# Last stage of a graph kernel: 64-row products in pairs, and the square root on ScalarE one period later

## The edit

The four products of the last stage that have only 64 useful rows are cut to 64 rows. `fc1` writes its hidden layer twice, to rows 0 to 63 and 64 to 127, and `fc2_s` and `fc2_vv` lie in rows 64 to 127 of the weights. `xs` (low rows) and `w_s` (high rows) are issued side by side, and so are `w_vs` and `w_vv`, both behind the second tile. The inverse root leaves GpSimd: ScalarE takes a square root behind `hid`, one period later than the power was taken, then a one-column Silu; VectorE takes the reciprocal, and its `shifted` part moves behind `outer`.

```diff
-    ("l1_xs", 128, 128), ("l1_xv", 96, 96), ("fc1", 128, 128), ("fc2_s", 128, 128),
-    ("fc2_vs", 128, 96), ("fc2_vv", 128, 96),
+    ("l1_xs", 64, 128), ("l1_xv", 96, 96), ("fc1", 128, 128), ("fc2_s", 64, 128),
+    ("fc2_vs", 64, 96), ("fc2_vv", 64, 96),
-HIGH = ("rbf_s", "rbf_vs")
+HIGH = ("rbf_s", "rbf_vs", "fc2_s", "fc2_vv")
...
-                    def root(i, u):
-                        pool.wait_ge(s4["q"], new(i, u))
-                        pool.tensor_tensor(r[u][:], q[u][:], half[:, 0:TG], ALU.pow).then_inc(s4["rstd"], 1)
-                        at(SUM, root)
...
                     def layer_1(i, u):
-                        pe.wait_ge(s4["Ts_sb"], new(i, u))
                         wait_before(pe, s4["m_vv"], i, u)
-                        job(3, W("l1_xs"), Ts[u][:], "xs_ps")
-                        pe.wait_ge(s4["Tv_sb"], new(i, u))
+                        for name in ("Ts_sb", "Tv_sb", "hid_sb"):
+                            pe.wait_ge(s4[name], new(i, u))
+                        job(3, W("l1_xs"), Ts[u][0:64, :], "xs_ps")
+                        job(1, W("fc2_s"), hid[u][64:128, :], "w_s")
                         job(0, W("l1_xv"), Tv[u][:], "xv_ps")
...
-                    def weights_vv(i, u):
+                    def weights_v(i, u):
                         pe.wait_ge(s4["q_s"], new(i, u))
-                        job(3, W("fc2_vv"), hid[u][:], "w_vv")
+                        job(2, W("fc2_vs"), hid[u][0:64, :], "w_vs")
+                        job(3, W("fc2_vv"), hid[u][64:128, :], "w_vv")
...
                         at(EDGE, layer_1)
-                        at(EDGE, weights_s)
                         at(NODE, tile, 0)
-                        at(EDGE, weights_vs)
                         at(NODE, tile, 1)
-                        at(EDGE, weights_vv)
+                        at(EDGE, weights_v)
...
+                    def root(i, u):
+                        act.wait_ge(s4["mv"], new(i, u))
+                        wait_old(act, s4["rstd"], i, u)
+                        nc.scalar.activation(q[u][:], mv[u][:, :, 1], ACT.Sqrt, bias=eps_col[:, 0:1]).then_inc(s4["q"], 1)
+                        wait_before(act, s4["silu"], i, u)
+                        nc.scalar.activation(silu_back[:], eps_col[:], ACT.Silu).then_inc(s4["silu"], 1)
...
                         at(EDGE, hidden)
+                        at(SCALE, root)
                         at(NODE, message)
...
                     def shifted(i, u):
+                        dve.wait_ge(s4["q"], new(i, u))
+                        v.reciprocal(r[u][:], q[u][:]).then_inc(s4["rstd"], 1)
                         dve.wait_ge(s4["rstd"], new(i, u))
...
-                        dve.wait_ge(s4["mv"], new(i, u))
-                        v.tensor_scalar(q[u][:], mv[u][:, :, 1], EPS, None, ALU.add).then_inc(s4["q"], 1)
...
                         at(SUM, add_self)
-                        at(SCALE, shifted)
                         at(EDGE, select)
                         at(SUM, residual)
                         at(NODE, outer)
+                        at(SCALE, shifted)
                         at(EDGE, spread)
```

More of the change, by code:

```diff
@@ L1404, in build @@
                       "q_s", "q_vs", "q_vv", "m_s", "m_vs", "m_vv", "msg_ps", "msgs_sb", "uy_sb", "msgv_sb", "tidx_f", "tgt", "sel_sb",
-                      "idx_ready", "agg_ps", "agg_sb", "o_sb", "gates_sb", "gv_ready", "u_ready", "bn", "mv", "q", "rstd", "shift",
+                      "idx_ready", "agg_ps", "agg_sb", "o_sb", "gates_sb", "gv_ready", "u_ready", "bn", "mv", "q", "silu", "rstd", "shift",
                       "out_ready", "prime"]
@@ L1434, in build @@
                 st, mv = two("st4", [P, TG, 6]), two("mv4", [P, TG, 2])
+                eps_col, silu_back = sb("eps_col", [P, 1]), sb("silu_back", [P, 1])
                 q, r, shift = two("q4", [P, TG]), two("r4", [P, TG]), two("shift4", [P, TG])
@@ L1765, in period @@
                         at(NODE, target)
+                    v.memset(eps_col[:], EPS)
                     v.memset(emb[0][:], 0.0)
@@ L1820, in pack_weights @@
         blk("l1_xv")[c::3, c::3] = g1("W1_v")
-        blk("fc2_vs")[:64, c::3] = g1("fc_w2")[:, 128:160]
-        blk("fc2_vv")[:64, c::3] = g1("fc_w2")[:, 160:192]
+        blk("fc2_vs")[:, c::3] = g1("fc_w2")[:, 128:160]
+        blk("fc2_vv")[:, c::3] = g1("fc_w2")[:, 160:192]
         blk("l1_vs")[c::3, c * 32:c * 32 + 32] = g1("W2_v")[64:96]
@@ L1832, in pack_weights @@
         blk("l1_xs")[:64, j::2] = g1("W1_s")
-        blk("fc2_s")[:64, 1 - j::2] = g1("fc_w2")[:, 64 * j:64 * j + 64]
+        blk("fc2_s")[:, 1 - j::2] = g1("fc_w2")[:, 64 * j:64 * j + 64]
         vec[64 * j:64 * j + 64, VCOL["gamma_s2"]] = g0("gamma_s")
@@ L1844, in pack_weights @@
     blk("proj_s1")[64:] = g0("Wps")
-    blk("fc1")[:8, :64] = g1("fc_w1")
+    for j in range(2):
+        blk("fc1")[:8, 64 * j:64 * j + 64] = g1("fc_w1")
+        vec[64 * j:64 * j + 64, VCOL["b_fc1"]] = g1("fc_b1")
     blk("l1_s")[1::2, 0:96] = g1("W2_s")[:64]
@@ L1849, in pack_weights @@
     blk("self_s")[:64] = g1("Wsc_s")
-    vec[:64, VCOL["b_fc1"]] = g1("fc_b1")
     vec[P - 1, VCOL["last_row"]] = 1.0
```

## What the kernel has to compute

```python
xs = s @ W1_s / np.sqrt(MUL0)                       # 64 x 64
xv = jnp.einsum('nmc,mk->nkc', v, W1_v) / np.sqrt(MUL1)
w = jax.nn.silu(edge_embed @ fc_w1 + fc_b1) @ fc_w2 + fc_b2      # 8 -> 64 -> 192
w_ss, w_sv, w_vs, w_vv = ...                        # 64, 64, 32, 32 columns of w
m0_a = w_ss * xs[src] * sh0[:, None]
m1_a = (w_sv * xs[src])[:, :, None] * sh1[:, None, :]
m1_b = w_vs[:, :, None] * xv[src] * sh0[:, None, None]
m0_b = w_vv * jnp.einsum('emc,ec->em', xv[src], sh1) / np.sqrt(3.0)
agg = jax.ops.segment_sum(msg, dst, num_segments=n) / np.sqrt(AVG_DEG)
...
feats = jnp.concatenate([silu(out_s[:, :64]), gated], axis=1)
x = _layernorm(x + (x + feats))                     # (u - mean) / sqrt(var + 1e-5), 160 columns
```

## The kernel as it stood

| what | value |
|---|---|
| median of three runs | 2498.77 us (2496.46 to 2502.05) |
| profiled execution, its own time | 2502.9 us |
| its span | 2501.1 us, granted clock of TensorE 0.959 |
| busy over the span | PE 2212.6, DVE 2032.1, POOL 1789.6, ACT 1404.6 us |
| last stage, 2140 to 2260 us (120 us) | PE 117.94, PEld 80.61, DVE 104.01, ACT 56.77, POOL 96.77 us busy; granted clock 1.00 |
| one period there: `sel` starts at | 2189.10 and again at 2201.25 us |
| `hid` (ACT) in that period | starts 2189.91, lasts 0.67 us |
| `r` by power on POOL (L1502), last stage | 1.05 us mean |
| POOL's gathers and scatters, last stage | 1.02 and 1.17 us mean, about 0.3 us of issue before each |

### One profiled run, no edit

One profiled execution on the slowest core, in us unless ns is written; L12 is line 12 of the kernel. 1 busy time (PEld: TensorE's weight loads), 2 busy tenths in 40 slices (PEclk: granted clock), 3 DMA queues, 4 the chain that ended last, 5 costly groups with the idle time before them and its releaser, 6 DMA issues. The chain is left out here.

```text
span 2501.1 us, 52479 instructions
## 1 busy us (share of the span) xinstructions
PE 2212.6 (88%) x12620; PEld 1572.0 (63%) x12620; DVE 2032.1 (81%) x6014; ACT 1404.6 (56%) x3163; POOL 1789.6 (72%) x1974
## 2 busy tenths in 40 slices
PE   0899999999999999999993699999959999999993
PEld 0566666666666666666662588888836666666662
DVE  1799997999999999988975688888728888888883
ACT  0666665666666666656651366667624444444442
POOL 2788887788888888877861266666646878888884
PEclk9999998999999999989986799999969999999997
DMA  5566565666666666655671467777646666666661
GB/s 170 171 198 191 185 197 152 181 196 187 197 186 184 188 194 187 189 173 179 182 159 48 127 214 223 228 231 231 209 139 165 174 174 178 182 185 188 190 198 42
DMA packets 277221, 448.54 MB, mean 179 GB/s; under 512 B 92514, under 2 KB 108456, under 8 KB 276946
## 3 DMA queue, kind: packets, MB, share of 16 engines
q1 hardware_dynamic: 199474, 309.42, 41.5%
q0 software_dynamic: 48896, 73.00, 11.8%
q10 hardware_dynamic: 28800, 65.55, 6.9%
HBM read 290.60 MB, written 171.76 MB: 185 GB/s over the span
## 5 line engine op out<-in xcount | busy, mean ns | idle before, releaser
L554 POOL DMA_INDIRECT xg<-in_x,sidx x208 | 220.2, 1059 | 114.2 <-issue 61.9
L1168 POOL DMA_INDIRECT x<-x1d,tidx x200 | 226.0, 1130 | 91.5 <-issue 71.0
L554 POOL DMA_INDIRECT xg<-in_x,didx x208 | 233.8, 1124 | 70.5 <-issue 70.5
L1509 POOL DMA_INDIRECT out_rows<-od,tidx x200 | 223.7, 1119 | 57.0 <-issue 56.7
L1496 POOL DMA_INDIRECT xg<-x,sidx x200 | 209.5, 1047 | 65.0 <-issue 59.8
L620 PE MATMUL banks<-rad,w_sb 64*96 64x512 f32 (+1 forms) x500 | 171.3, 644 | 55.3 <-DVE p_s L836 35.5
L766 ACT ACTIVATE x1n<-xn,shift,r 128x160 f32<-128x160 f32 x400 | 175.1, 511 | 39.0 <-ACT outn L798 32.7
L798 ACT ACTIVATE outn<-un,shift,r 128x160 f32<-128x160 f32 x400 | 174.7, 513 | 6.7 <-POOL shift L594 6.6
L1638 ACT ACTIVATE agg<-banks 128x192 f32<-128x192 f32 x200 | 66.3, 331 | 198.2 <-PE banks L1588 198.1
L697 PE MATMUL banks<-w_sb,Ts 128*128 128x96 f32 x800 | 160.1, 283 | 3.8 <-ACT Tv L781 1.8
L687 PEld LDWEIGHTS banks<-id_sb,x1n 128*128 128x128 f32 (+1 forms) x800 | 92.8, 135 | 105.9 <-issue 105.8
(11 more groups left out here) (237 smaller groups left out, 7135.3 us busy)
## 6 DMA issues: line engine op xcount, KB each, us to landing
ybc<-edge_rows SPq DMA_DIRECT2D x250, 192.0 KB
xn<-in_x SPq DMA_DIRECT2D x100, 320.0 KB, 4.8
x<-x1n ACTq DMA_DIRECT2D x100, 320.0 KB, 4.9
out_rows<-outn ACTq DMA_DIRECT2D x100, 320.0 KB, 2.4
ybc<-edge_rows SPq DMA_DIRECT2D x100, 256.0 KB
dline<-dst_line SPq DMA_DIRECT2D x100, 256.0 KB
self_rows<-selfo SPq DMA_DIRECT2D x50, 384.0 KB
selfo<-self_rows SPq DMA_DIRECT2D x50, 384.0 KB
```

Source lines behind the costliest of these rows:

```text
L554: pool.indirect_dma_start(out=xg[u][:, side * TG + t, :], out_offset=None, in_=x, in_offset=bass.IndirectOffsetOnAxis(ap=idx[:, t:t + 1], ...
L1168: pool.indirect_dma_start(out=x1, in_=x1d[u][:, t, :], in_offset=None, out_offset=bass.IndirectOffsetOnAxis(ap=tidx[u][:, t:t + 1], axis=0 ...
L1509: pool.indirect_dma_start(out=out, in_=od[u][:, t, :], in_offset=None, out_offset=bass.IndirectOffsetOnAxis(ap=tidx[u][:, t:t + 1], axis=0 ...
```

## Forecast, written ahead of the run

The prediction took TensorE and GpSimd to set the pace at 12.15 us per group; with the root the ring came to about 12.4 us, +0.25 to +0.4 per group, some +15 us over 50 groups: 2514 us, range 2468 to 2540.

## On the chip

Run time went up by 2.0%.

The changed kernel took 2550.56 us (median of four runs, 2544.12 to 2557.22), the kernel before 2499.92 us: a ratio of 1.0204, 95% interval 1.0175 to 1.0234. The forecast was 2514 us with 2540 as its upper end. It is slower, as forecast, but by 50.6 us and not by 15.

What follows compares the result with a forecast made beforehand.

Steps and rivals of the forecast that it cites:

- The root was priced at 3.0 us: ScalarE between hid and the copy of msg: two table loads of 1.283 us and two tiny functions of about 0.2 us.
- absorb 0.7 us of the delay: Ahead of the aggregate: VectorE was busy until 2193.54 before the change, which was to take up 0.7 us of the copy's delay.
- the sum over the section of the four tiles: Last tile to next last tile: late scaling adds some 0.45 us, paired weights return most, ring about 12.4 us.
- The way to the other side: Last stage: tiles return the whole weight pair, root hides more; ring about 11.5 us, 2468 us; faster by over 0.2%: 0.25.
- GpSimd's 10.9 us: GpSimd per group in the last stage: without the power, 1.05 us, and a gap of about 0.2, it could run at about 10.9 us.

## Afterwards

### Why the prediction was wrong

The main cause of the slowdown is the pair of ScalarE table loads (1.283 us each) that the square root brought into every group of the last stage, between hid (the Silu of the hidden layer) and the copy of msg. With Silu in place of the root, so that no table was loaded, and with all the rest of the change, the period fell from 12.91 to 11.83 us and the kernel took 0.9923 of the time before (0.9877 to 0.9969); with the loads it took 1.0204. The stage became 48.3 us longer: some 34 us are longer periods and some 14 us are TensorE's lower clock in nine of them.

The period is a ring through VectorE and the tiles. VectorE adds up o_sb, builds the selection matrix, forms residual and layer-norm sums and starts the vector messages (uy); TensorE sums four tiles by target, each taking in the copied sums (agg) of the one before; the last copy releases the next o_sb. With the root and its loads, the way from o_sb to uy is longer by ScalarE (gates, hid, load, root, load, tiny Silu, copy of msg) than by VectorE's own work, and VectorE waits 1.0 us for that copy. Means in us over the ordinary periods of each kernel's trace, 1950 to 2430 us:

| kernel | o_sb to uy | uy to tile 0 | tile 0 to next o_sb | period |
|---|---|---|---|---|
| before | 5.48 | 1.28 | 5.39 | 12.15 |
| pairs, root and shift left where they were | 5.47 | 1.28 | 5.27 | 12.02 |
| root on ScalarE, shift behind msg, whole products | 6.23 | 1.28 | 5.39 | 12.91 |
| the whole change | 6.23 | 1.28 | 5.39 | 12.91 |
| the whole change, shift ahead of uy | 6.23 | 1.28 | 5.27 | 12.78 |
| the whole change without table loads | 5.17 | 1.27 | 5.40 | 11.83 |

- The pace before the change was said to be set by TensorE and GpSimd together. That does not hold for GpSimd. With the pairs alone its work was the same and again without a gap, yet the period fell to 12.02 us: one of its scatters took 1.56 us instead of 1.69. The ring in the table set the pace, with TensorE in its last part and VectorE in its first.
- Two 64-row products were priced at little more than one. Right: 1.10 us for two, measured in the last stage. The two pairs were said to save 1.5 us of TensorE; by the starts of the products it is 1.37 us (1.06 and 1.03 us to the next product, where two whole ones took 1.74 and 1.72). The period shows 0.13 us of it; the rest became waits, for the most part.
- The root was priced at 3.0 us, and the copy of msg at 3.7 us behind hid's start. Right: 3.71 us. ScalarE's busy share of 56% over the kernel before did not help, as what counts is the 1.76 us of idle time at that one place.
- VectorE was said to absorb 0.7 us of the delay, and tile 0 to start 0.5 us later. It started 0.73 us later, and VectorE absorbed 0.55 us: the hand-overs from the copy (2193.05 + 0.47 = 2193.52) to uy (2193.68) and from msg (2194.28 + 0.56 = 2194.84) to tile 0 (2194.97) cost 0.29 us, of which the sum held 0.05.
- The step that failed is the sum over the section of the four tiles. It was said that VectorE's reciprocal and shift, now behind msg, make ScalarE's first scaling hold agg's copy back by 0.45 us, that the paired weights give most of this back, and that the ring comes to about 12.4 us. These terms do not give 12.4: with tile 0 0.5 us later and the section no shorter than before, the period is at least 12.65 us. And both terms were too large. The late shift costs 0.13 us: moved ahead of uy, it made the section 5.27 us instead of 5.39. The pairs give back 0.12 us, as tile 1 now waits 0.23 us for tile 0's copied sums where a whole product had stood. From tile 0 to the next hid it took 7.25 us before and 7.25 us after. So the delay of tile 0 went into every period in full: 12.91 us instead of 12.4, some 34 us over the stage instead of 15.
- The clock was left out altogether. Nine periods of 49 ran partly at the lower level behind TensorE's wait of 1.4 to 1.6 us, and cost 14 us; in a second execution it was seven. With a second, useless product in that wait, which left 0.35 to 0.6 us of it (once 0.7), the clock stayed at 1.00 from the second period on and the stage was 12.2 us shorter, though TensorE had more to do. With whole products instead of pairs, which fill the wait too (0.7 to 0.9 us of it left, once 1.0), no period was at the lower level, and the stage took 623.4 us instead of 638.0. So beside the longer ring the pairs made these executions longer.
- The way to the other side, a ring of 11.5 us, was not to be had either. Even without loads the ring through VectorE holds the period at 11.83 us, so the most that this change could gain was about 0.3 us x 50 = 15 us, and not the distance to GpSimd's 10.9 us. Even these 0.3 us come from VectorE, which has less to do between o_sb and uy (5.17 us instead of 5.48).

The Trainium skill, "ScalarE: Activation LUTs", section "What ACT_TABLE_LOAD costs", gives 1283 ns for the load, which these traces show to the nanosecond, and says a drain of about 1380 ns comes with every switch. Here none is seen: hid ends at 2190.01, the load starts at 2190.03, and the root starts at 2191.33. The same page's rule, in its section "Table sets: the hidden batching unit", is to batch calls by table set; by it the root would be taken for many groups at once, which no run here tried.

What stays open: the wait before tile 0 is not enough for the lower clock by itself. With the shift ahead of uy it was as long (1.43 us, once 1.55), and no period behind the first was slow. The second wait of 0.23 us in the tiles, which that kernel lacks, does not explain it alone: in the first slow period of the changed kernel the clock fell 0.1 us behind the start of tile 0 (1930.8 and 1930.67), ahead of any second wait. That kernel, and the one with the useless product, were profiled once each, so that the waits bring the lower clock is likely and not shown.

### What to carry to other kernels

An engine with much idle time can still be on the ring that sets the period: ask how long it idles at the very place where work is put, and what the next engines wait for there. Here two table loads per turn (2.57 us) met 1.76 us of idle time. An engine without a gap need not set the pace: look whether its instructions take longer at one place, and follow the ring that comes back to itself without a wait for that engine. Before counting on a saving, add up that ring with the change in it, because the gain ends there; and a saving on TensorE that only becomes a wait may be paid for with its clock.

### What the runs showed of the hardware

TensorE's clock in this stage went with some tenths of a microsecond of wait. With alternating waits of about 1.2 to 1.3 and 1.43 us before tile 0, nine and seven of 49 periods were partly at the lower level, all of them with a wait of 1.42 to 1.56 us and none with the shorter one; with at most 0.7 us, and with at most 1.0 us, none was. The lower level came for about 3.4 us, in some of the periods with the longer wait only, and cost 1.2 to 1.6 us of the period each time. With the shift ahead of uy the same waits brought no slow period, in one execution.

A table load takes 1283 ns, and in all 100 of this stage the next activation starts 0.01 us behind it. In the kernel before and with the pairs alone, a scatter of GpSimd takes about 1 us at three places of the period, and 1.70 and 1.56 us at the fourth, where it starts 0.12 and 0.25 us behind VectorE's o_sb.
